# A pipelined Flamingo block on one core: the offsets that order each engine's steps are moved

## What was changed

Only numbers in the tables move; every engine has the same instructions. A moved offset matters where it passes that of another step. Worked out from the offsets, for the steady part:

- TensorE: f_dn (208.18 for 210, every 48) stands ahead of one s, one pt and one up that it stood behind. The moves of q, pt and pv pass nothing.
- VectorE: rs (140.42 for 142.5, every 24) stands ahead of a swiglu; q ahead of a mask; last (101.93 for 100.85, every 96) behind a wo. The moves of max, a_lnx and f_x0 pass nothing.
- ScalarE and GpSimd: nothing is passed.
- SyncE (which issues transfers): k (104.66 for 89.0) and v (131.24 for 117.84) come later, so that in every second row a store is issued ahead of them.

In the last group the pace goes from 2.5 to 2.53 and offsets of attention and MLP move by up to 1.7, those of k and v by more.

```diff
-PE_AT = {... "q": 111.78, "s": 118.2, "pt": 124.25, "pv": 126.08, ... "f_dn": 210, ...}
+PE_AT = {... "q": 111.4, "s": 118.2, "pt": 124.29, "pv": 126.04, ... "f_dn": 208.18, ...}
-ACT_AT = {... "q": 110.57, ... "f_xt": 184.23, ...}
+ACT_AT = {... "q": 110.19, ... "f_xt": 184.51, ...}
-DVE_AT = {... "last": 100.85, ... "a_lnx": 108.79, "mask": 110.34, "q": 110.39, "max": 120.46, ... "f_x0": 177.59, ... "rs": 142.5, ...}
+DVE_AT = {... "last": 101.93, ... "a_lnx": 108.87, "mask": 110.34, "q": 110.01, "max": 120.71, ... "f_x0": 178.18, ... "rs": 140.42, ...}
-POOL_AT = {"gather": -81.52, ...}
+POOL_AT = {"gather": -81.42, ...}
-SP_AT = {"x": -80, "m": 86.36, "k": 89.0, "v": 117.84, "store": 215.0}
+SP_AT = {"x": -80, "m": 86.36, "k": 104.66, "v": 131.24, "store": 215}
...
-LAST_T0, PACE = GROUP * (NG - 1) + 119.2, 2.5
-PE_LAST = {"s": 0, "pt": 3.5, "pv": 6.1, "rT": 11.4, "wo": 14.4, "f_xt": 34.4, ...}
-ACT_LAST = {"exp": 1.7, "pt": 4.3, "rT": 11.8, "f_xt": 34.8, "f_g": 36, "f_ht": 48.6}
-DVE_LAST = {"mask": -3.0, "max": 0.5, "rs": 11.0, ... "f_x0": 27.0, "f_x2": 29.6, ...}
+LAST_T0, PACE = GROUP * (NG - 1) + 119.2, 2.53
+PE_LAST = {"s": -0.36, "pt": 3.22, "pv": 6.33, "rT": 11.4, "wo": 14.84, "f_xt": 32.73, ...}
+ACT_LAST = {"exp": 1.7, "pt": 4.3, "rT": 12.04, "f_xt": 33.67, "f_g": 35.68, "f_ht": 48.6}
+DVE_LAST = {"mask": -3, "max": 0.75, "rs": 11.23, ... "f_x0": 27.59, "f_x2": 30.43, ...}
-SP_LAST = {"v": -6.0, "m": -12.0, "k": -12.0, "store": 53.8}
+SP_LAST = {"v": 0.36, "m": -12, "k": -0.42, "store": 53.8}
```

More of the change, by code:

```diff
@@ L49 @@
 GROUP = 96.0
[L50 to L60, removed]
@@ L61 @@
-SP_AT = {"x": -80, "m": 86.36, "k": 89.0, "v": 117.84, "store": 215.0}
+PE_AT = {"xnT": -22.71, "logits": -16.05, "up": -1.24, "down": 6.44, "cbc": 12.83, "back": 103.94, "nxT": 110.9, "q": 111.4, "s": 118.2,
+    "pt": 124.29, "pv": 126.04, "wo": 147.6, "f_xt": 181.33, "f_g": 184.32, "f_u": 184.68, "f_ht": 202.83, "f_dn": 208.18,
+    "qs": 115, "rT": 143.5}
+ACT_AT = {"xnT": -21.52, "logits": -8.93, "tanh": -0.24, "cbc": 13.22, "nxT": 109.82, "q": 110.19, "exp": 120.17, "pt": 124.92,
+    "f_xt": 184.51, "f_g": 185.55, "f_ht": 202.94, "qs": 116, "rT": 144}
@@ new lines @@
+DVE_AT = {"mix": -37.37, "ln": -30.97, "lnx": -24.4, "xnT": -18.39, "logits": -12.72, "places": -8.44, "gated": 1.52, "swiglu": 3.35,
+    "combine": 28.32, "last": 101.93, "back": 107.18, "a_ln": 107.28, "a_lnx": 108.87, "mask": 110.34, "q": 110.01, "max": 120.71,
+    "o": 145.67, "wo": 149.7, "f_ln": 173.87, "f_x0": 178.18, "f_x2": 179.55, "f_gu": 187.21, "f_h0": 192.03, "f_h2": 196.04,
+    "f_dn": 212.4, "qs": 116.6, "rs": 140.42, "mix2": -34.4}
+POOL_AT = {"gather": -81.42, "ln": -28.71, "logits": 3.52, "acc": 31.22, "resid": 103.86, "a_ln": 105.86, "f_ln": 170.25, "f_x1": 179.75,
+    "f_x3": 184.72, "f_h1": 192.91, "f_h3": 198.01}
@@ L66 @@
         "quad": ("s", "pt", "pv", "exp", "max")}
-STEPPED = {"qs": (0, 0.2, 2.0, 2.2)}
+STEPPED = {"qs": (0, 0.2, 2, 2.2)}
 ROW_LATER = {"f_g": (0, 1.6), "f_u": (0, 1.6), "f_ht": (0, 1.2), "f_gu": (0, 2.4)}
@@ L73 @@
 LAST_ROW, LAST_PAIR = B - TG, NPAIR - TG // 2
-LAST_T0, PACE = GROUP * (NG - 1) + 119.2, 2.5
-PE_LAST = {"s": 0, "pt": 3.5, "pv": 6.1, "rT": 11.4, "wo": 14.4, "f_xt": 34.4, "f_g": 35.2, "f_u": 35.9, "f_ht": 48.3, "f_dn": 50.3}
-ACT_LAST = {"exp": 1.7, "pt": 4.3, "rT": 11.8, "f_xt": 34.8, "f_g": 36, "f_ht": 48.6}
-DVE_LAST = {"mask": -3.0, "max": 0.5, "rs": 11.0, "o": 14.0, "wo": 14.8, "f_ln": 25.0, "f_x0": 27.0, "f_x2": 29.6, "f_gu": 36.6,
-            "f_h0": 39.1, "f_h2": 42.3, "f_dn": 51.8}
+LAST_T0, PACE = GROUP * (NG - 1) + 119.2, 2.53
+PE_LAST = {"s": -0.36, "pt": 3.22, "pv": 6.33, "rT": 11.4, "wo": 14.84, "f_xt": 32.73, "f_g": 35.2, "f_u": 35.9, "f_ht": 48.3,
+    "f_dn": 50.3}
+ACT_LAST = {"exp": 1.7, "pt": 4.3, "rT": 12.04, "f_xt": 33.67, "f_g": 35.68, "f_ht": 48.6}
+DVE_LAST = {"mask": -3, "max": 0.75, "rs": 11.23, "o": 14, "wo": 14.8, "f_ln": 25, "f_x0": 27.59, "f_x2": 30.43, "f_gu": 36.6,
+    "f_h0": 39.1, "f_h2": 42.3, "f_dn": 51.8}
 POOL_LAST = {"f_ln": 25.9, "f_x1": 28.9, "f_x3": 30.3, "f_h1": 40.8, "f_h3": 43.4}
-SP_LAST = {"v": -6.0, "m": -12.0, "k": -12.0, "store": 53.8}
+SP_LAST = {"v": 0.36, "m": -12, "k": -0.42, "store": 53.8}
 LAST_LATER = {"f_g": 1.4, "f_u": 1.4, "f_gu": 1.4, "f_ht": 0.4}
```

## What the kernel has to compute

```python
# four residual blocks; tanh(g) are scalars
x = x + tanh(g_xattn[0]) * moe8(_layernorm(x), ctx)     # 8 experts 128-512-128, relu, top 2 chosen from ctx
x = x + tanh(g_ffn[0])   * moe4(_layernorm(x))          # 4 experts 128-512-128, silu gate, top 2
x = x + tanh(g_xattn[1]) * attention(_layernorm(x), ctx, ctx, mask)   # 16 heads of 8
x = x + tanh(g_ffn[1])   * fp4_mlp(_layernorm(x))       # 128-352-128, silu gate

# moe4: every expert is computed for every token, then weighted
h = silu(einsum('td,edf->etf', xf, w1)) * einsum('td,edf->etf', xf, w3)
out = einsum('te,etd->td', gates, einsum('etf,efd->etd', h, w2))
# attention, per row and head
p_attn = softmax(where(mask == 0, -1e9, q @ k.T / sqrt(8)));  o = (p_attn @ v) @ Wo.T + bo
# fp4_mlp: blocks of 16 are rounded to FP4 steps ahead of each product
h = silu(fp4_linear(x, w_gate)) * fp4_linear(x, w_up);  y = fp4_linear(h, w_down)
```

## The kernel as it stood

| | |
|---|---|
| time, median of 3 runs | 1094.68 us (1091.43 to 1100.58) |
| profiled execution | 1091.24 us, span 1089.5 us |
| TensorE busy (PE) | 866.9 us, 80% |
| VectorE busy (DVE) | 769.4 us, 71% |
| ScalarE busy (ACT) | 557.9 us, 51% |
| GpSimd busy (POOL) | 408.6 us, 38% |
| 556 to 652 us, inside the steady part | PE 82.06, DVE 78.18, ACT 55.62 of 96 us |
| 1036 to 1090 us, the end | PE 40.54, DVE 36.36, ACT 20.46 of 54 us |

### Its profile

The page is one execution under the profiler, slowest core; times in us unless marked ns, Lnnn a source line. Parts: engine busy times, 40 slices in busy tenths (PEclk is TensorE's granted clock), DMA queues, the critical chain, the costliest instruction groups (busy, mean ns, idle before and its releaser), DMA issues. The chain is left out here.

```text
span 1089.5 us, 17178 instructions
## 1 busy us (share of the span) xinstructions
PE 866.9 (80%) x4656; PEld 584.6 (54%) x4656; DVE 769.4 (71%) x2687; ACT 557.9 (51%) x1744; POOL 408.6 (38%) x503
## 2 busy tenths in 40 slices
PE   6441299999469798799889879888888897987777
PEld 6321288878345455455555555555655555554455
DVE  3624376556458588689769868877986886876775
ACT  2632176556212275565556556655655654665661
POOL 3377643333431402623523353261353323323132
PEclk9985599999769999999899999999999999999998
DMA  9699768666120101200111020121011110011100
GB/s 265 243 359 356 259 221 276 242 236 231 64 44 1 32 16 20 47 13 18 29 32 28 13 47 14 24 42 24 18 23 37 21 23 18 13 23 22 25 9 11
DMA packets 140355, 93.66 MB, mean 86 GB/s; under 512 B 79866, under 2 KB 120292, under 8 KB 136292
## 3 DMA queue, kind: packets, MB, share of 16 engines
q1 hardware_dynamic: 135108, 82.06, 25.5%
q0 software_dynamic: 4096, 8.40, 2.5%
q10 hardware_dynamic: 1056, 2.10, 0.7%
HBM read 59.46 MB, written 33.06 MB: 85 GB/s over the span
## 5 line engine op out<-in xcount | busy, mean ns | idle before, releaser
L833 ACT ACTIVATE pr<-M,nmax 128x128 f32<-128x128 f32 x512 | 181.1, 369 | 89.6 <-DVE nmax L1150 89.0
L1150 DVE CUSTOM_DVE_ANT_0 M<-M,mneg 128x128 f32<-128x128 f32 x512 | 132.6, 320 | 18.5 <-PE M L1423 18.1
L1381 PE MATMUL Y<-h,w_f 128*128 128x512 f32 x256 | 138.9, 629 | 0.0
L838 ACT ACTIVATE pT<-M 128x512 f32<-128x512 f32 x120 | 72.0, 600 | 113.8 <-PE M L1428 113.7
L1215 PE MATMUL U<-xn_hi,w_hi 128*128 128x512 f32 x256 | 119.9, 468 | 10.4 <-DVE h L1094 9.2
L1090 DVE SCALAR_TENSOR_TENSOR h<-h,U 128x512 f32<-128x512 f32 x128 | 87.5, 684 | 36.2 <-ACT h L804 35.4
L833 ACT ACTIVATION_READ_ACCUMULATOR pr<-M,nmax 128x1 f32 x512 | 106.1, 207 | 0.0
L804 ACT ACTIVATE h<-U 128x512 f32<-128x512 f32 x128 | 76.5, 598 | 55.1 <-PE U L1219 46.9
L991 DVE TENSOR_TENSOR h_lo<-h,h_hi 128x512 fp32r<-128x512 f32 x92 | 63.7, 693 | 56.1 <-POOL h_hi L612 51.5
L1219 PE MATMUL U<-xn_lo,w_hi 128*128 128x512 f32 x256 | 103.3, 404 | 0.0
L1216 PE MATMUL U<-xn_hi,w_lo 128*128 128x512 f32 x256 | 103.2, 403 | 0.0
(11 more groups left out here) (373 smaller groups left out, 2031.0 us busy)
## 6 DMA issues: line engine op xcount, KB each, us to landing
wt<-w_dram SPq DMA_DIRECT2D x23, 1024.0 KB, 4.8
w_dram<-wt SPq DMA_DIRECT2D x8, 1024.0 KB, 8.6
xs_dram<-xr SPq DMA_DIRECT2D x1, 5888.0 KB, 20.2
ys_dram<-acc SPq DMA_DIRECT2D x12, 256.0 KB, 2.9
key_stack<-k_dram SPq DMA_DIRECT2D x192, 16.0 KB
wt<-k_dram SPq DMA_DIRECT2D x192, 16.0 KB
ys_dram<-part SPq DMA_DIRECT2D x11, 256.0 KB, 3.0
pr<-in_L_xattn_W SPq DMA_DIRECT2D x8, 256.0 KB, 6.5
```

Of the source, the lines that this page charges most:

```text
L833: done = nc.scalar.activation(pr[i % 2][:, c], bank[:, c], ACT.Exp, bias=nmax[i % 4][:, r:r + 1], scale=-1.0, accum_out=rsum[b % 2][:, HB ...
L838: nc.scalar.activation(pT[i % 2][:, :], bank[:, :], ACT.Copy).then_inc(emptied, 1)
L1150: ins = nc.vector.tensor_tensor_reduce(bank[:, c], bank[:, c], mneg[i // HB % 2][:, :], 1.0, BIG, ALU.add, ALU.min, nmax[i % 4][:, r:r + 1])
L1381: nc.tensor.matmul(Y[:, :], w2_f[:, e, cs], h32[i % 3][:, :], start=(c == 0), stop=(c == FC - 1)).then_inc(down_done, 1)
```

## On the chip

New time over old: 0.9926, so faster.

| | before | after |
|---|---|---|
| median | 1094.88 us (1090.12 to 1100.58) | 1086.30 us (1081.11 to 1091.88) |
| ratio after/before, 95% interval | | 0.9926 (0.9910 to 0.9941) |
| span of the profiled execution | 1089.5 us | 1081.5 us |

The account below looks back on a forecast made before the run. No engine was taken as full in the steady part: TensorE works about 82 us of each 96 and loses the rest in short waits. 1094.7 - 8 - 3 + 3 gave about 1087 us, range 1076 to 1098.

Parts of the forecast that it names:

- f_dn at the boundaries: At a group's boundary f_dn fills TensorE's 1.19 us wait for the swiglu product: 1.2 us in each of seven groups, 8 us.
- f_dn in mid-group: f_dn fills TensorE's 1.32 us wait for exponentials, most comes back at the next transpose: 0.4 us a group, 3 us gained.
- early rs: rs ahead of a swiglu product idles VectorE up to 0.6 us per row; one row in four costs 0.4, 3 us lost.
- last group: The moved offsets and pace of the last group: counted as 0, 3 us either way.
- later loads of keys and values: k and v issued later on SyncE: said, together with the mask, to change little.
- The slow outcome: Early rs delays the swiglu product and an up's second half 0.6 us in 28 rows, f_dn's gain given back: 1105 us.

## Afterwards

### Why the prediction was right

The kernel after took 1086.3 us where 1087 was forecast, and the main step held: the gain comes from f_dn, the last matmuls of the MLP of a row pair, moved on TensorE into a wait at each group's boundary. Moved there alone, it made the kernel 6.8 us faster (ratio 0.9938, 0.9914 to 0.9963), where the whole change made it 8.1 us faster. That the total came out within 1 us is luck: three other terms were off by 2 to 5 us, in both directions, and these errors cancelled.

| term of the sum | forecast | measured |
|---|---|---|
| f_dn at the boundaries | -8 | -6.8 |
| f_dn in mid-group | -3 | -0.2, not told from nothing |
| early rs | +3 | +5.1, on top of the other parts |
| last group | 0 | -5.0, alone |
| later loads of keys and values | 0 | -0.3, not told from nothing |

**The boundary (right, with one source missed).** The reason given was that TensorE waits there 1.2 us for a swiglu product which VectorE is late with, that f_dn can run in that time, and that VectorE then waits 1.2 us less for the query copies. With f_dn moved alone, at the boundaries and in mid-group, that wait of VectorE fell by only 0.6 us a group. Another 0.8 us a group was VectorE's wait for f_dn's own result, which disappeared. Together this is 1.4 us a group, and the third group, at full granted clock in both kernels, became 1.4 us shorter (90.09 us for 91.44).

**Mid-group (right mechanism, sized too high).** The forecast said that most of a filled wait of 1.32 us would come back at the next transpose, because VectorE sets when the exponentials start, and still counted 3 us. With f_dn moved in mid-group alone the kernel gained nothing (0.9998, 0.9983 to 1.0012): 0.36 us of the wait stayed, 0.55 us appeared at the next transpose, and VectorE's first maxima of two quads stayed 4.65 us apart. With both moves of f_dn the kernel took 1084.57 us, 9.6 us faster (0.9912, 0.9886 to 0.9938); that this is more than the 6.8 of the boundaries alone can't be told from noise.

**The early rs (right direction, sized too low).** The reciprocal of a row's sums was moved ahead of a swiglu product, while the last exponential of the row was still running. The forecast had VectorE idle up to 0.6 us per row and counted one row in four. The wait came as forecast, 0.63 us in a row of mid-group. With rs late again the changed kernel took 1079.86 us (0.9879 against 0.9926 of the change). With rs early only in the row at the boundary it took 1078.24 us, with rs early only in the three other rows 1087.09 us. So the loss lies in three rows of four. In the fourth the reciprocal also passes two of the query copies, which the forecast did not see: VectorE waits 1.4 us for them anyway, and the reciprocal fits into that wait. Why rs alone, without f_dn, cost nothing measurable (1.0010, 0.9990 to 1.0029) is not settled. Its two groups at full clock took 91.76 and 91.83 us, against 91.05 and 91.44 before; over seven groups that would be 3.9 us, more than the interval allows (3.2 at most), so these two groups do not settle it either.

The slow outcome that the forecast warned of, 1105 us, does not follow from its own terms: 0.6 us in each of 28 rows is 17 us, which with f_dn's gain given back makes about 1111 us.

**The last group (put at nothing without a reason).** The forecast had it at zero, 3 us either way, without reading its rows. Its tables alone made the kernel 5.0 us faster (0.9954, 0.9934 to 0.9975). Of that, the profiled execution shows 3.3 us from the last q to the end (86.04 us for 89.31), and 1.3 of these are TensorE's busy time, 67.56 us for 68.86, at a mean granted clock of 0.94 there for 0.92. Its waits fell by the other 2.0. On TensorE the output product now stands behind the next scores, and the MLP's transposes ahead of pt and pv. TensorE's waits from 960 us on contain these before:

```profile
PE M L1428 <- ACT pr L833: 5.0, 6, 2.0
PE M L1444 <- DVE rwide L1158: 4.9, 3, 2.0
...
PE U L1456 <- ACT late L847: 1.8, 3, 0.7
...
PE M L1447 <- DVE OT L1164: 1.2, 3, 0.5
```

and with the tables of the last group alone:

```profile
PE M L1428 <- ACT pr L833: 7.9, 7, 3.9
...
PE M L1444 <- DVE rwide L1158: 2.4, 3, 1.0
...
PE U L1461 <- POOL hh L629: 1.1, 1, 1.1
...
PE U L1456 <- ACT late L847: 0.5, 1, 0.5
...
PE M L1447 <- DVE OT L1164: 0.2, 1, 0.2
```

Over all banks, the waits for the widened reciprocals (rwide) fell from 4.9 to 2.4 us, those for the output row (OT) from 2.8 to 0.7 and those for the copy of the MLP's input (late) from 2.3 to 0.5. Against this the waits for exponentials (pr) rose from 5.6 to 8.3 us and those for the quantised hidden rows (hh) from 0.2 to 1.9. Which of the moves in these tables brings the gain stays open; only f_gu's was tried by itself. Taken back in the changed kernel with rs late, it left the time at 1080.72 us, not told apart from 1079.86.

**Everything together.** Alone, f_dn and the last group add up to 14.6 us; the two together and nothing else gave 10.7 us, and the full change without the early rs 13.2 (0.9879). These differences are within the noise of such sums. The best versions tried have rs late, except perhaps at the boundary: 1079.86 us with rs late everywhere, 1078.24 us with rs early at the boundary (0.9873, 0.9844 to 0.9902), and 1078.20 us with rs late and the loads as before (0.9863, 0.9830 to 0.9897). They are not told apart.

### What to carry to other kernels

Before a step is moved into a wait, ask what the engine that is waited for is doing. Two equal-looking waits of TensorE for work that hangs on VectorE, of 1.2 and 1.3 us, were worth 6.8 us and nothing here: at the first place VectorE was late because it had itself stood waiting, 3.8 us a group for the query's low half, and at the second it was busy without a gap. The next wait of the same kind shows whether the time came back. An instruction that is moved ahead of a ready one should have its own input ready where its engine has no slack; here the early reciprocal cost 5 us in three rows of four and nothing in the fourth, where the engine waited anyway. And a part of the change whose rows were not read, here the last group, should widen the range instead of being counted as zero.

### What the runs showed that was not expected

The steady groups of one kernel, with one order, differ by steps of 1.1 to 1.6 us that go with the granted clock. From one q matmul to the next, groups two to six, with the mean granted clock of that stretch:

```
before                91.05 and 91.44 us at 1.00   92.41 and 92.60 at 0.98   93.26 at 0.96
f_dn alone            89.70 and 90.09 us at 1.00   91.11, 91.29, 91.37 at 0.98
after                 90.68 us at 1.00             91.62 to 92.03 at 0.98
rs early at boundary  89.48, 89.53, 89.58 at 1.00  91.08 and 91.26 at 0.98
```

Groups are best compared at the same place and the same clock. f_dn then gives about 1.4 us a group (the third group at full clock, 90.09 against 91.44). The early rs costs about 0.8 us (the fifth group at 0.98, 91.90 us after against 91.08 with rs early at the boundary alone); over six or seven groups that is the 5 us measured. The dips of the clock in these groups sit where TensorE has two waits close together; in the kernel before, TensorE's timeline in one such group reads:

```profile
896.32 0.39 PE L1216 MATMUL U<-xn_hi,w_lo 128*128 128x512 f32 x1
...
902.66 0.66 PE L1385 MATMUL M<-ident,acc 128*128 128x128 f32 x4 [0.94 <-DVE xatt L1168]
...
905.30 1.09 PE L1428 MATMUL M<-ident,pr 128*128 128x128 f32 x4 [1.76 <-ACT pr L833]
...
906.61 0.63 PE L1216 MATMUL U<-xn_hi,w_lo 128*128 128x512 f32 x1
```

After waits of 0.94 and 1.76 us the same matmul takes 0.63 instead of 0.39 us, and the granted clock from 904 to 908 us is 0.59 of 2.4 GHz, so for most of that time it was at the lower level of 1.2 GHz. Not every group with these waits has the dip: in the same trace a group with waits of 0.93 and 1.75 us, at 628 and 631 us, kept the full clock. The Trainium skill (TensorE: Matmul & The Clock Gate, "HAM oscillation — how this bites in real kernels") tells of kernels that lose time because gaps in TensorE's work send its clock to half rate. This trace agrees in part: the clock was lower right behind two such waits, and on the mean a group at a clock of 0.98 took 1.1 to 1.6 us more than one of the same kernel at 1.00, but the same waits in another group left the clock as it was. The change left these two waits as they were (0.77 and 1.69 us after); no run tried to fill them.
